# Windowed attention and a box filter over 32 images: the order of work within a slot, in pairs of slots and slot by slot

### What is the reference?

```python
def reference(x, qkv_w, qkv_b, proj_w, proj_b, rel_table):    # x: (32, 56, 56, 96) float32
    x = x + _L0_conv_ref(_gn(x), qkv_w, qkv_b, proj_w, proj_b, rel_table)
    x = x + _L1_conv_ref(_gn(x))
    return x

def _gn(v, G=32, eps=1e-05):                # over an image and 3 channels
    g = v.reshape(B_, H_, W_, G, C_ // G)
    m = jnp.mean(g, axis=(1, 2, 4), keepdims=True)
    s = jnp.var(g, axis=(1, 2, 4), keepdims=True)
    return ((g - m) / jnp.sqrt(s + eps)).reshape(v.shape)

def _L0_conv_ref(x, ...):                   # WIN = 7, SHIFT = 3, HEADS = 12, L = 49, d = 8
    xs = jnp.roll(x, shift=(-SHIFT, -SHIFT), axis=(1, 2))      # then windows of 7x7 tokens
    qkv = xw @ qkv_w.T + qkv_b
    q = q * d ** (-0.5)
    attn = jnp.einsum('bhqd,bhkd->bhqk', q, k) + bias[None]    # + mask of the shifted windows
    attn = jax.nn.softmax(attn, axis=-1)
    out = jnp.einsum('bhqk,bhkd->bhqd', attn, v)
    out = out @ proj_w.T + proj_b                              # windows back, rolled back
    return out

def _L1_conv_ref(x):                        # WINDOW = (1, 5, 20): rows, columns, channels
    s = box_sum(x, 2, 5)
    num = box_sum(s * s, 3, 20)
    d = box_sum(box_sum(x * x, 2, 5), 3, 20)
    denum = d * norm[None, :, :, None]
    return jnp.nan_to_num(num / denum, nan=1.0)
```

### Which lines change?

Every slot of TensorE begins with `times_v`, scores and (where due) `values`, then the transposes of the scores, and then the work on banks A, B and C, each in a fixed place. VectorE begins each slot with the operations that read the banks and comes to `add_bias` and `maximum` behind them; ScalarE and GpSimd are ordered anew, and some offsets move by a few slots. Instructions, tiles and buffers are the same.

```diff
--- before.py
+++ after.py
@@ -43,13 +43,13 @@
 
 
 
-LOAD_AT, FILL_AT, STATS_AT, HIGH_AT, LOW_AT = -78, -50, -49, -25, -31
+LOAD_AT, FILL_AT, STATS_AT, HIGH_AT, LOW_AT = -78, -50, -49, -29, -23
 QK_AT, V_AT, O_AT, TURN_O_AT, PROJ_AT, X1_AT, X1_STATS_AT = -15, 0, 6, 7, 8, 9, 11
-STAGE_AT = -10
+STAGE_AT = -13
 
 QK_AHEAD, X_AHEAD = (1 - QK_AT) // 4, (2 - FILL_AT) // 4
-Y_AT, PAIR_AT, FOUR_AT, BOX_AT = 47, 42, 47, 48
-SQ_AT, DEEP_AT, WIDE_AT, RATIO_AT, OUT_AT, STORE_AT = 48, 50, 51, 52, 53, 54
+Y_AT, PAIR_AT, FOUR_AT, BOX_AT, BOX_SQ_AT = 44, 44, 45, 46, 50
+SQ_AT, DEEP_AT, WIDE_AT, RATIO_AT, OUT_AT, STORE_AT = 47, 50, 51, 52, 53, 54
 
 NORM1 = dict(aggr=-21, mean=-20, dev=-20, var=-19, root=-19, scale=-18, weights=-16, high=-16, fold=-15)
 NORM2 = dict(aggr=39, mean=40, dev=40, var=41, root=41, scale=42)
@@ -586,38 +586,31 @@
             pe.wait_ge(dve_fills, len(scores_operands) + 1)
             for s in range(FIRST_SLOT, END_SLOT + 1):
                 wait_for_statistics(s)
+                for j in steps(s - 3):
+                    times_v(j)
+                for j in steps(s + 1):
+                    scores(j)
                 for U in units(s, V_AT):
                     values(U)
-                for j in steps(s - 3) if s % 2 == 0 else []:
-                    times_v(j)
-                for j in steps(s + 1) if s % 2 == 0 else []:
-                    scores(j)
+                for j in steps(s - 1):
+                    turn_scores(j)
                 for U in units(s, FILL_AT):
                     turn_x(U)
+                for G in groups(s, DEEP_AT):
+                    deep_squares(G)
+                for U in units(s, PROJ_AT):
+                    project_o(U)
+                for m in images(s, NORM1["weights"]):
+                    norm_weights(m)
                 for G in groups(s, WIDE_AT):
                     wide_squares(G)
-                for G in groups(s, DEEP_AT):
-                    deep_squares(G)
+                    deep_y(G)
+                for G in groups(s, RATIO_AT):
+                    turn_x1(G)
                 for U in units(s, TURN_O_AT):
                     turn_o(U)
-                for G in groups(s, WIDE_AT):
-                    deep_y(G)
-                for j in steps(s - 1) if s % 2 == 0 else []:
-                    turn_scores(j)
-                for j in steps(s - 1) if s % 2 == 1 else []:
-                    turn_scores(j)
-                for m in images(s, NORM1["weights"]):
-                    norm_weights(m)
-                for U in units(s, PROJ_AT):
-                    project_o(U)
-                for G in groups(s, RATIO_AT):
-                    turn_x1(G)
                 for U in units(s, QK_AT):
                     qk(U)
-                for j in steps(s + 1) if s % 2 == 1 else []:
-                    scores(j)
-                for j in steps(s - 3) if s % 2 == 1 else []:
-                    times_v(j)
                 for which, at in enumerate((NORM1, NORM2)):
                     for m in images(s, at["mean"]):
                         norm_mean(m, which)
@@ -782,28 +775,28 @@
             act.wait_ge(ones_ended, 1)
             act.wait_ge(dve_setup, 3)
             for s in range(FIRST_SLOT, END_SLOT + 1):
-                for G in groups(s, Y_AT - 1):
+                for G in groups(s, BOX_SQ_AT):
+                    square_box(G)
+                for U in units(s, V_AT):
+                    keep_v(U)
+                for G in groups(s, WIDE_AT):
+                    invert(G)
+                for U in units(s, TURN_O_AT):
+                    keep_o(U)
+                for j in steps(s - 1):
+                    exponentials(j)
+                for G in groups(s, Y_AT):
                     normalise(G)
-                for G in groups(s, BOX_AT + 2):
-                    square_box(G)
-                for G in groups(s, SQ_AT + 1):
-                    square(G)
                 for U in units(s, FILL_AT):
                     keep_x(U)
-                for U in units(s, V_AT):
-                    keep_v(U)
                 for G in groups(s, DEEP_AT):
                     keep_squares(G)
-                for j in steps(s - 1):
-                    exponentials(j)
-                for G in groups(s, WIDE_AT - 1):
-                    invert(G)
                 for m in images(s, NORM1["high"]):
                     high_weights(m)
+                for G in groups(s, SQ_AT):
+                    square(G)
                 for U in units(s, QK_AT):
                     high_qk(U)
-                for U in units(s, TURN_O_AT - 1):
-                    keep_o(U)
                 for which, at in enumerate((NORM1, NORM2)):
                     for m in images(s, at["dev"]):
                         norm_deviation(m, which)
@@ -964,40 +957,34 @@
                     make_tables()
                 for U in units(s, X1_AT):
                     add_residual(U)
+                for m in images(s, NORM1["fold"]):
+                    fold(m)
+                for U in units(s, O_AT):
+                    invert_sums(U)
+                for G in groups(s, RATIO_AT):
+                    scale_boxes(G)
+                    scale_squares(G)
+                    ratio(G)
+                for G in groups(s, OUT_AT):
+                    result(G)
+                for U in units(s, O_AT):
+                    divide_o(U)
+                for j in steps(s + 1):
+                    add_bias(j)
+                for U in units(s, STATS_AT):
+                    stats_of_x(U)
+                for U in units(s, X1_AT):
+                    if U % UNITS == UNITS - 1:
+                        stats_of_x1(U)
+                for j in steps(s + 1):
+                    maximum(j)
                 for U in units(s, X1_STATS_AT):
                     if U % UNITS < UNITS - 1:
                         stats_of_x1(U)
-                for G in groups(s, RATIO_AT - 1):
-                    scale_boxes(G)
-                for U in units(s, O_AT):
-                    invert_sums(U)
-                for m in images(s, NORM1["fold"]):
-                    fold(m)
-                for G in groups(s, RATIO_AT - 1):
-                    scale_squares(G)
-                for G in groups(s, RATIO_AT):
-                    ratio(G)
-                for U in units(s, O_AT):
-                    divide_o(U)
-                for G in groups(s, OUT_AT):
-                    result(G)
-                for U in units(s, X1_AT):
-                    if U % UNITS == UNITS - 1:
-                        stats_of_x1(U)
-                for j in steps(s + 1) if s % 2 == 1 else []:
-                    add_bias(j)
-                for j in steps(s + 1) if s % 2 == 0 else []:
-                    add_bias(j)
                 for U in units(s, QK_AT + 1):
                     low_k(U)
                 for U in units(s, QK_AT):
                     low_q(U)
-                for U in units(s, STATS_AT - 1):
-                    stats_of_x(U)
-                for j in steps(s + 1) if s % 2 == 0 else []:
-                    maximum(j)
-                for j in steps(s + 1) if s % 2 == 1 else []:
-                    maximum(j)
                 for m in images(s, NORM2["aggr"]):
                     norm_mean(m, 1)
                 for m in images(s, NORM1["aggr"]):
@@ -1071,23 +1058,23 @@
             pool.memset(XH[0:C, UNITS * TOK:], 0.0).then_inc(ones_ended, 1)
 
             for s in range(FIRST_SLOT, END_SLOT + 1):
+                for G in groups(s, BOX_AT):
+                    box(G)
+                for U in units(s, X1_AT + 1):
+                    if U % UNITS == UNITS - 1:
+                        wrap(U)
+                for j in steps(s + 1):
+                    shift(j)
                 for U in units(s, X1_STATS_AT + 1):
                     if U % UNITS < UNITS - 1:
                         wrap(U)
-                for G in groups(s, BOX_AT - 1):
-                    box(G)
-                for U in units(s, HIGH_AT - 5):
+                for U in units(s, LOW_AT):
+                    low_x(U)
+                for U in units(s, HIGH_AT):
                     high_x(U)
-                for U in units(s, LOW_AT + 3):
-                    low_x(U)
-                for j in steps(s + 1):
-                    shift(j)
-                for U in units(s, X1_AT + 1):
-                    if U % UNITS == UNITS - 1:
-                        wrap(U)
-                for G in groups(s, PAIR_AT + 2):
+                for G in groups(s, PAIR_AT):
                     pairs_of_y(G)
-                for G in groups(s, FOUR_AT - 2):
+                for G in groups(s, FOUR_AT):
                     fours_of_y(G)
```

### What did one profiled run look like?

How to read it: one execution, slowest core, us unless ns; L and a number is a source line. 1 busy time by engine, 2 the same in 40 slices (tenths; PEclk the granted TensorE clock), 3 DMA queues, 4 the chain that set the end, 5 groups by cost and what they waited for, 6 DMA issues and landing times.

```text
span 3313.5 us, 146873 instructions
## 1 busy us (share of the span) xinstructions
PE 3148.4 (95%) x60544; PEld 2618.7 (79%) x60544; DVE 2778.9 (84%) x4882; ACT 2374.2 (72%) x4705; POOL 2263.4 (68%) x2522
## 2 busy tenths in 40 slices
PE   4999999999999999999999999999999999999997
PEld 3778888888888887888888888888888788888785
DVE  4788888888888888888888888888888888888882
ACT  2577777777777777777777777777777777777764
POOL 4567667666667666767666677676677676777763
PEclk8999999999999999999999999999999999999995
DMA  3333333333333333333333333333333333333320
GB/s 87 74 89 83 91 91 83 87 92 82 89 93 83 88 91 81 89 95 81 86 90 85 87 95 84 85 91 85 87 95 84 83 91 86 87 95 74 75 65 23
DMA packets 385697, 280.20 MB, mean 85 GB/s; under 512 B 261931, under 2 KB 384908, under 8 KB 385036
## 3 DMA queue, kind: packets, MB, share of 16 engines
q1 hardware_dynamic: 384652, 270.69, 33.4%
q10 hardware_dynamic: 384, 0.11, 0.0%
HBM read 39.35 MB, written 38.54 MB: 24 GB/s over the span
## 4 chain that ended last, share of the span: by engine, by line
PE 86%; ACT 7%; issue 3%; DVE 2%; POOL 1%; SPq 1%; ACTq 0%; DMA 0%; DVEq 0%; POOLq 0%
PE pP L472 17%; PE pO L487 15%; PE pS L460 9%; PE pM L561 6%; PE pM L555 6%; PE pM L572 5%; PE pM L510 5%; PE pM L442 4%; PE pM L394 4%; PE pM L400 3%; PE pM L500 3%; PE pM L402 2%; PE pM L401 2%; PE pM L581 2%; ACT V L659 1%
## 5 line engine op out<-in xcount | busy, mean ns | idle before, releaser
L1061 POOL TENSOR_TENSOR T<-T,MX 128x588 f32<-128x588 f32 x1024 | 1213.0, 1185 | 583.8 <-DVE MX L832 580.3
L825 DVE TENSOR_TENSOR T<-pS,table 128x588 f32<-128x588 f32 x1024 | 781.9, 764 | 360.3 <-PE pS L460 358.8
L669 ACT ACTIVATE P<-pP 128x588 f32<-128x588 f32 x1024 | 674.8, 659 | 256.6 <-PE pP L472 228.8
L472 PE MATMUL pP<-K,T 113*128 113x113 f32 x6144 | 788.9, 264 | 15.2 <-POOL T L1061 8.2
L832 DVE TENSOR_REDUCE MX<-T 128x12 f32<-128x588 f32 x1024 | 775.1, 757 | 18.0
L487 PE MATMUL pO<-V,P 128*49 128x18 f32 x24576 | 696.0, 197 | 45.5 <-ACT g L702 39.8
L487 PEld LDWEIGHTS pO<-V,P 128*49 128x49 f32 x24576 | 660.9, 126 | 52.4 <-ACT g L702 45.0
L472 PEld LDWEIGHTS pP<-K,T 113*128 113x128 f32 x6144 | 629.5, 143 | 71.7 <-issue 24.3
L1026 POOL TENSOR_TENSOR y<-Y 96x472 f32<-96x472 f32 x224 | 217.1, 969 | 440.2 <-ACT Y L746 440.2
L460 PE MATMUL pS<-KE,QS 128*64 128x196 bf16 (+1 forms) x8192 | 474.7, 232 | 19.2 <-DMA KE<-KS 13.8
L460 PEld LDWEIGHTS pS<-KE,QS 128*64 128x64 bf16 x8192 | 301.7, 109 | 135.1 <-issue 81.2
(11 more groups left out here) (94 smaller groups left out, 5872.1 us busy)
## 6 DMA issues: line engine op xcount, KB each, us to landing
KE<-KS SPq DMA_DIRECT2D x512, 147.0 KB
KS<-knh SPq DMA_DIRECT2D x768, 49.0 KB
QS<-qnh SPq DMA_DIRECT2D x768, 49.0 KB
out<-tok_out SPq DMA_DIRECT2D x384, 84.0 KB
tok_in<-x SPq DMA_DIRECT2D x224, 84.0 KB
KS<-knl SPq DMA_DIRECT2D x384, 49.0 KB
QS<-qnl SPq DMA_DIRECT2D x384, 49.0 KB
tok_in<-x SPq DMA_DIRECT2D x224, 63.0 KB
```

The costliest lines, as they stand in the source:

```text
L472: mm = pe.transpose(pP[:, c, QN * at:QN * at + QN], T[j % 4][0:QN, 2 * h:2 * h + 2, :], pick)
L669: act.activation(P32[j % 3][:, :, :].rearrange("p (c a w) q -> p c a (w q)", c=2, w=2), src, ACT.Exp).then_inc(p_made, 1)
L825: dve.tensor_tensor(T[j % 4][:, :, 0:L].rearrange("p (b h) k -> p b h k", b=2), pS[:, :, 0:HALF].rearrange("p b (h k) -> p b h k", k=L), t ...
L1061: pool.tensor_tensor(t, t, MX[j % 4][:, :].unsqueeze(2).broadcast_to([128, HEADS, L]), ALU.subtract).then_inc(shifted, 1)
```

### How long did it take before?

| | |
|---|---|
| time, median of 3 runs | 3311.63 us (3309.83 to 3312.91) |
| the profiled execution | 3315.31 us, its span 3313.5 us |
| mean granted TensorE clock | 0.983 of full speed |
| TensorE matmuls busy (PE) | 3148.4 us, 95% |
| TensorE weight loads (PEld) | 2618.7 us, 79% |
| VectorE (DVE) | 2778.9 us, 84% |
| ScalarE (ACT) | 2374.2 us, 72% |
| GpSimd (POOL) | 2263.4 us, 68% |
| TensorE's largest wait in the steady part: attention output for a group norm's statistics (`g`) | 39.8 us, 62 times |

### What did the forecast say?

The prediction took TensorE, as the sum of what it issues, to bound the kernel: 3311.6 - 55 (csq) - 20 (small waits) + 123 (width changes) - 20 (hidden) = 3339 us. It gave 3337 us, range 3265 to 3392.

### What happened to the run time?

New time over old: 0.9976, so close to no change.

| | before | after |
|---|---|---|
| median of 13 runs | 3311.63 us (3305.00 to 3317.43) | 3302.40 us (3301.82 to 3305.84) |
| ratio after / before | | 0.9976, 95% interval 0.9968 to 0.9984 |
| profiled span | 3313.5 us | 3300.8 us |
| mean granted TensorE clock | 0.983 | 0.986 |

What follows compares the result with a forecast made beforehand.

Steps and rivals of the forecast that it cites:

- the first at 103 us net: TensorE's added changes between narrow and wide operations: 123 us, of which some 20 us hides at the image boundaries.
- the second at 75: Waits removed from TensorE: 55 us for csq and some 20 us of small waits on VectorE and GpSimd.
- what bounds the kernel after: TensorE bounds the steady part: a slot of 3.2 us is the sum of what it issues.
- the price of a change of width: On TensorE, entering narrow operations costs 0.10 us, leaving about 0.14; two more of each per unit, 123 us over 256 units.
- some 20 us do not show at the image boundaries: Some 20 us of the 123 hides at image boundaries, where the chain of statistics waits anyway.
- The forecast's strongest way out: Attention output behind a wide operation pays nothing, VectorE and GpSimd waits vanish: about 3265 us; chance of faster 0.28.
- the wait for csq: The wide sum's weight load waits for ScalarE's copy, 0.25 us in each of 224 groups; minus 55 us.
- the other waits: TensorE's small waits on VectorE and GpSimd should shrink by some 20 us.
- the wait for the statistics: TensorE's wait for the statistics, 39.8 us, stays.
- no new wait: VectorE, at 84%, reaches add-bias in each slot early enough, so no new wait was expected.

### Why was the prediction wrong in its direction?

**The main cause.** The new order costs about 130 us for changes between narrow and wide operations on TensorE and gives back about 145 us of waits net; the kernel went from 3311.6 to 3302.4 us. Two large terms nearly cancel. The forecast had the first at 103 us net and the second at 75, half its size, so its terms add up to 28 us more than before (3339.6 us, which it gives as 3339 and then as 3337). That the sign came out as a gain is decided while the pipeline fills. In the one traced execution of each kernel, the first 209 us of the old trace are 15.3 us shorter in the new one, the 2971 us behind them are 5.1 us longer, and the end is 2.5 us shorter.

**Right: what bounds the kernel after.** The prediction took TensorE for the sum of its operations. After the change it is: the chain holds a unit of 12.33 us of TensorE alone. Before it was not quite. In the middle of an image a unit took 12.21 us at the median and 12.27 at the mean, but during the fill, where TensorE's own sum is about 9.4 us (an estimate: 12.21 less the 2.78 of the last stage's blocks), a chain through VectorE's bias and maximum and GpSimd's shift made it 10.9 us.

**Right in kind, too low in size: the price of a change of width.** The prediction gave 0.10 us for entering the narrow operations (scores, values, attention output, 49 to 64 weight columns) and 0.14 for leaving them, 0.48 us in each unit and 123 us in all. Leaving came out as said: score transposes 0.73 against 0.58. Entering did not: attention output takes 0.66 us behind a wide operation against 0.52 to 0.55 without one, in all four slots, and only two scores give 0.10 back, 0.33 us for 0.20. So a unit pays 0.60 us, and 256 units would pay 153. The whole program pays about 130: some 20 us do not show at the image boundaries, as the forecast had it.

**What shows it to be a price of the order.** With scores moved behind the score transposes in the new kernel, one more change there and back in each of 1024 slots, the affected operations rose by 247 us, 0.24 us each time, and the only wait of TensorE that grew with them was that of values, by 40.6 us. So it is a price of the order itself and not a wait for data. The Trainium skill, "TensorEngine Tiling (Array Packing)", Key Properties, says that a change of tiling mode, not merely of tile, drains TensorE; the narrow operations here write the two halves of the partitions in turn, and such a drain would fit the 0.24 us, but no run here shows that it is the cause. The forecast's strongest way out, that attention output behind a wide operation pays nothing, was false.

**Right: the wait for csq, ScalarE's copy of the sums over channels.** 55 us were to go with the wide sum's wait for it; the wide sum fell by 54.5 us. The size is partly luck: of the 55.1 us that the weight loads waited, 9.3 us in 10 long waits stayed, and the other 214 waits cost 0.25 us each, more than the idle time shows.

**The step that failed: the other waits.** The prediction allowed 20 us for them, going by TensorE's idle time between matmuls; 122 us went. That count leaves out waits which the modelled end of the matmul before covers: the wide sum's matmuls show 7.7 us of idle time where its weight loads show 55.1. Measured from end to end, the q and k projections waited 54 us, mostly for VectorE's residual add to free the bank that they write; score transposes waited 31 us, the transposes of attention output 17 us, and smaller ones 20. The rows were there: the weight loads of the projections waited 28.6 us under the name of GpSimd's XL and 19.1 under that of VectorE's WL, and their first matmul stood in the chain at 0.22 to 0.37 us where its like take 0.17.

**Also missed: the fill, and two waits that grew.** The forecast counted 256 equal units and had no term for the fill, which moved by more than the whole kernel did. Of its 15.3 us, 7.4 are in one unit in which the old kernel's granted clock was 0.50 and the new one's 0.96; the rest is nearly all the shorter unit at full clock. What of the early clock belongs to the order was not tried apart. At the image boundaries attention output that waits for statistics costs 0.73 us in both kernels, and the norm's matmuls ahead of it fell from 0.26 to 0.09 us, which is where the 20 us of changes are hidden. But the forecast kept the wait for the statistics at 39.8 us, and it grew to 57.7. The variance's matmul now follows the projections at once, and ScalarE copies k before it takes up the statistics: it starts on them 0.34 us behind that matmul's end in the new trace, at the median, and 0.04 us in the old one, where scores and attention output stood between. And values began to wait for ScalarE's copy of attention output, 12.7 us, where no new wait was expected.

**Why the waits went: the orders of TensorE and of the other engines together.** TensorE's new order with the others left in the old one took 3892 us; the others' new order with TensorE's old one took 4455 us; both together 3302. In the first, TensorE waited 257 us for VectorE to add the bias; in the second, VectorE waited 1484 us for scores, and the mean granted clock was 0.919 and 0.871 in the two traces, against 0.983 before. So neither half is the cause: "VectorE frees the banks first" and "scores first on TensorE" are one schedule. One row goes with it: VectorE's idle time ahead of `add_bias` fell from 360.3 to 82.2 us. That this is how VectorE comes to the banks before TensorE wants them is argued from that row and not shown by a run.

**Why taking one wait away from the old order did not help, in two tries.** With the wide sum of squares moved behind the transposes of attention output in the old kernel, its 54.6 us of waiting vanished and the time still went from 3314 to 3321 us: the channel sums waited for VectorE instead (+30.8 us), then the projections (+12.0). With the projection of attention output moved ahead of the score transposes, the q and k projections waited 46.3 us less and the kernel took 3506 us. And with one border of four slots put back into a pair in the new kernel, 61.8 us of attention output were saved, yet it took 3386 us: ScalarE's exponentials and VectorE's residual add came too late. In these runs the pairs save the changes of width only where every other engine's order leaves room for the late scores.

**What stays open.** The share of each reordered engine, GpSimd and the moved offsets included, was not tried apart from the others, in the fill least of all; and whether an order of the other engines exists that supports one pair without new waits was not tried either.

### What carries over to other kernels?

On a kernel whose engines each run a fixed order over shared banks, price a reordering by two sums: what each operation costs behind its new neighbour, and the waits measured from the end of one operation to the end of the next, not by the idle time between them. Look at the fill and the end apart from the steady part: here they decided the sign. Move the orders of all engines as one: here either half alone cost more than sixty times what the whole is worth. A wait that another engine's loop stands behind may only move when it is taken away, as two did here; look first at whether the other engine is idle elsewhere in the same loop, as VectorE was for 360 us here.

### What did the runs show of the hardware?

- A change between operations with at most 64 weight columns that write the two halves of the partitions and operations with 96 or more costs about 0.24 us there and back, 0.10 on entering ahead of scores (0.14 ahead of attention output) and 0.13 to 0.18 on leaving.
- The granted clock can fall to half after a stretch in which TensorE stands idle only briefly: 1.00 in one stretch of 10 us with 1.46 us of idle time in gaps of up to 1.20 us, and 0.51 in the next, where six score transposes took 1.32 us in place of 0.73. The same gaps came some 40 us later without a fall, so the waits alone do not foretell it.
- The semaphore's way from VectorE or ScalarE to TensorE is 0.14 to 0.15 us here (1551.23 to 1551.38, 1518.57 to 1518.71, and 200 times from the residual add to the q projection in the kernel before).
